# Expert results stored by slot and gathered per token in the next projection, in a two-layer attention and mixture-of-experts kernel

## The edit

In layer 0 a new `route_two` ranks the experts of a token and keeps two ranks per token. It puts slots in one global numbering, so that 32 one-hot rows (16 token tiles by 2 ranks) replace 128 (16 by 8 experts), and it keeps in SBUF, for each token and rank, its slot (`where`) and its weight (`share`). `experts` with `plain=True` takes the gather indices on VectorE, does not weigh the results, and SyncE stores each pair's results as one plain block at its slots in `placed` (62 tiles of 128 rows, 8.1 MB). `placed` is cleared with zeros during `project_out`. There are no scatters and no accumulators in layer 0. In the second `project`, GpSimd gathers for each group of 512 tokens 8 tiles (4 token tiles by 2 ranks) from `placed` with indirect DMAs, between its splits of the context, and VectorE adds weight times row to x, which stays in SBUF. Layer 1's route and experts are as before.

```diff
-def project(nc, tag, x_sb, c_sb, ctx_sb, va, ident, his, los, srcs, bqk, bv, operands, first=None, acc=None):
+def project(nc, tag, x_sb, c_sb, ctx_sb, va, ident, his, los, srcs, bqk, bv, operands, first=None, placed=None):
...
-        halves = [ctx_sb[:, GT * n:GT * (n + 1), :] for n in range(GROUPS)]
-        raw = m.sb("raw", [P, FC * nw, D]) if acc is not None else ctx_sb
+        terms = [[ctx_sb[:, GT * n:GT * (n + 1), :] for n in range(GROUPS)],
+                 [operands.qs[2 + n // 2][:, GT * (n % 2):GT * (n % 2 + 1), :].bitcast(F32) for n in range(GROUPS)]]
+        raw = m.sb("raw", [P, FC * nw, D]) if placed is not None else ctx_sb
...
-                    else:
-                        sp.dma_start(x, rows(acc[0], g)).then_inc(x_in[g], 16)
-                        sp.dma_start(halves[g], rows(acc[1], g)).then_inc(x_in[g], 16)
...
+                def collect(g):
+
+                    for t in range(GT * g, GT * (g + 1)):
+                        for r in range(RANKS):
+                            pool.indirect_dma_start(
+                                out=terms[r][g][:, t - GT * g, :], out_offset=None, in_=placed[0],
+                                in_offset=bass.IndirectOffsetOnAxis(ap=placed[2][:, NT * r + t:NT * r + t + 1], axis=0)
+                                ).then_inc(x_in[g], 16)
+
                 for b in range(B):
                     u, i = b % 2, b // 2
+                    if first is None and (b == 1 or b % 2 == 0 and b >= 2):
+                        collect(b // 2)
...
-                    dve.wait_ge(x_in[g], 16 if first is not None else 32)
+                    dve.wait_ge(x_in[g], 16 if first is not None else 16 * RANKS * GT)
                     if first is None:
-                        x = x_sb[:, GT * g:GT * (g + 1), :]
-                        dve.tensor_tensor(x, x, halves[g], ALU.add).then_inc(summed, 1)
-                        dve.wait_ge(summed, g + 1)
+                        for r in range(RANKS):
+                            for t in range(GT * g, GT * (g + 1)):
+                                dve.scalar_tensor_tensor(out=x_sb[:, t, :], in0=terms[r][g][:, t - GT * g, :],
+                                                         scalar=placed[1][:, r, t:t + 1], in1=x_sb[:, t, :],
+                                                         op0=ALU.mult, op1=ALU.add).then_inc(summed, 1)
+                            dve.wait_ge(summed, GT * (RANKS * g + r + 1))
...
+            @block.gpsimd
+            def _(pool):
+                pool.memset(zeros[:], 0.0).then_inc(zeroed, 1)
+
+            @block.sync
+            def _(sp):
+                sp.wait_ge(zeroed, 1)
+                for n in range(0, PLACES, PLACES // 2):
+                    sp.dma_start(placed[n:n + PLACES // 2].rearrange("n p d -> p n d"),
+                                 zeros[:].to_broadcast([P, PLACES // 2, D])).then_inc(cleared, 16)
...
+RANKS = 2
+COLS2 = 2 * (RANKS * T // PAIR + NE - 1) + 4
+PLACES = 2 * (RANKS * T // PAIR + NE - 1 + T // PAIR)
...
+def route_two(nc, tag, x_sb, ident, tables, weights, rows, router, share, where, cleared):
...
+                for g in range(GROUPS):
+                    n = NT // GROUPS
+                    sp.wait_ge(xn_made, n * (g + 1))
+                    sp.dma_start(rows[g * n * P:(g + 1) * n * P].rearrange("(n p) d -> p n d", p=P),
+                                 xn[:, n * g:n * (g + 1), :]).then_inc(rows_out, 16)
+                weights.load(sp, 1)
+                sp.wait_ge(rows_out, 16 * GROUPS)
+                sp.wait_ge(cleared, 32)
...
+                act.wait_ge(consts, 10)
+                act.wait_ge(hi_made, 1)
+                act.activation(kind[:, :, 0, :], hot_hi[:], ACT.Copy, scale=lane1[:, 0:1]).then_inc(kinds_made, 1)
...
+                pe.wait_ge(masked, 1)
+                pe.wait_ge(consts, 10)
+                pe.matmul(pcount[:, 0:NT, :], tril[:], M[:], start=True, stop=False, skip_group_check=True)
+                for t in range(NT):
+                    done = pe.matmul(pcount[:, t + 1:NT + 1, :], allone[:],
+                                     bc(M[:, t, :].unsqueeze(1), [P, NT - t, NE]), start=False, stop=(t == NT - 1),
+                                     skip_group_check=True)
+                done.then_inc(counted, 1)
+
+                pe.wait_ge(kinds_made, 2)
+                for i in range(SEL):
+                    pe.wait_ge(lo_made, i + 1)
+                    done = pe.matmul(ptab[:], hot_lo[:, i, :], kind[:, i], start=(i == 0), stop=(i == SEL - 1))
+                done.then_inc(tab_mm, 1)
...
+                do(dve.tensor_reduce(rank[:], ahead[:], AXX, ALU.add))
+                dve.tensor_scalar(M[:], rank[:], float(RANKS), None, ALU.is_lt).then_inc(masked, 1)
+
+                for r in range(RANKS):
+                    chain.step(dve.tensor_scalar(sel[:, r], rank[:], float(r), None, ALU.is_equal))
+
+                dve.wait_ge(counted, 1)
+                do(dve.tensor_scalar(tables.pairs[:, 2, :], pcount[:, NT, :], PAIR - 1.0, float(PAIR), ALU.add, ALU.max))
+                do(dve.tensor_scalar(tables.pairs[:, 0, :], tables.pairs[:, 2, :], 8, None, ALU.arith_shift_right))
+                do(dve.tensor_copy(cnt[:], tables.pairs[:, 0, :]))
+                do(dve.tensor_tensor(spread[:], bc(cnt[:].unsqueeze(1), [P, NE, NE]), before[:], ALU.mult))
+                do(dve.tensor_reduce(first[:], spread[:], AXX, ALU.add))
+                do(dve.scalar_tensor_tensor(out=slot[:], in0=bc(first[:].unsqueeze(1), [P, NT, NE]), scalar=float(PAIR),
+                                            in1=pcount[:, 0:NT, :], op0=ALU.mult, op1=ALU.add))
+                do(dve.tensor_tensor(prod[:], sel[:], bc(slot[:].unsqueeze(1), [P, RANKS, NT, NE]), ALU.mult))
+                do(dve.tensor_reduce(part[:, 0, :].rearrange("p (r t) -> p r t", r=RANKS), prod[:], AXX, ALU.add))
+                do(dve.tensor_copy(where[:], part[:, 0, :]))
+                chain.step(dve.tensor_scalar(parti[:, 0], where[:], P - 1, None, ALU.bitwise_and))
+                do(dve.tensor_scalar(parti[:, 1], where[:], 7, None, ALU.arith_shift_right))
+                do(dve.tensor_copy(part[:], parti[:]))
+                dve.tensor_tensor(hot_hi[:], bc(lanes[:, 0:COLS2].unsqueeze(1), [P, SEL, COLS2]),
+                                  bc(part[:, 1, :].unsqueeze(2), [P, SEL, COLS2]), ALU.is_equal).then_inc(hi_made, 1)
+                dve.wait_ge(hi_made, 1)
+                dve.tensor_tensor(kind[:, :, 1, :], hot_hi[:], bc(tiles[:].unsqueeze(2), [P, SEL, COLS2]),
+                                  ALU.mult).then_inc(kinds_made, 1)
+                for i in range(SEL):
+                    dve.tensor_scalar(hot_lo[:, i, :], lanes16[:], part[:, 0, i:i + 1], None, ALU.is_equal).then_inc(lo_made, 1)
+
+                do(dve.tensor_copy(tables.pairs[:, 1, :], first[:]))
+                do(dve.tensor_tensor(last[:], first[:], cnt[:], ALU.add))
+                do(dve.tensor_scalar(tables.pairs[:, 2, :], last[:], -1.0, None, ALU.add))
+
+                dve.wait_ge(from_exp, 1)
+                do(dve.tensor_tensor(prod[:], sel[:], bc(V[:].unsqueeze(1), [P, RANKS, NT, NE]), ALU.mult))
+                do(dve.tensor_reduce(share[:], prod[:], AXX, ALU.add))
+                do(dve.tensor_tensor(top[:], share[:, 0, :], share[:, 1, :], ALU.add))
+                do(dve.reciprocal(top[:], top[:]))
+                do(dve.tensor_tensor(share[:], share[:], bc(top[:].unsqueeze(1), [P, RANKS, NT]), ALU.mult))
+
+                dve.wait_ge(tab_mm, 1)
+                do(dve.tensor_reduce(found[:], ptab[:].rearrange("p k c -> p c k"), AXX, ALU.add))
+                do(dve.tensor_scalar(tables.gather[:, 0:COLS2], found[:], -1.0, 0.0, ALU.add, ALU.max))
...
+                if plain:
+                    def store(q):
+                        sp.wait_ge(y_out, 2 * q + 2)
+                        sp.sem_inc(sent, 1)
+                        sp.dma_start(acc[0][bass.ds(2 * q, 2)].rearrange("n p d -> p n d"), ys[:]).then_inc(stored, 16)
+
+                    def opening(e, q):
+                        if e >= 1:
+                            store(q - 1)
+                        if e + 2 < NE:
+                            weights.load(sp, e + 2)
+
+                    sp.dma_start(spot[:], tables.gather[:, 0:1]).then_inc(stored, 16)
+                    each(sp, lambda e, q: store(q - 1), opening=opening)
+                    end = last_pair(sp, NE - 1)
+                    store(end)
+                    sp.wait_ge(stored, 16 * end + 32)
+                    sp.sem_inc(sent, 1)
+                else:
+                    for e in range(2, NE):
+                        weights.load(sp, e)
...
+                def fetch(q):
+
+                    settle(g_index, q + 1)
+                    for t in range(2):
+                        pool.indirect_dma_start(out=xg[:, t, :], out_offset=None, in_=rows,
```

(102 more changed lines are left out.)

134 lines of the change are left out of this document (added).

## What the kernel has to compute

```python
x = x + L0_xattn(layernorm(x), ctx, ctx)      # with output projection
x = x + L0_ffn(layernorm(x))                  # E = 8, TOPK = 2, inner 256
x = x + L1_xattn(layernorm(x), ctx, ctx)      # no output projection
x = x + L1_ffn(layernorm(x))                  # E = 8, 1 to 6 experts a token, inner 672

def L0_ffn(h):
    logits = h @ router_weight.T
    top_logits, top_idx = top_k(logits, 2)
    scores = softmax(top_logits)
    out = 0
    for e in range(8):
        gate, up = split(h @ w1[e].T)
        out += combine[:, e:e+1] * ((silu(gate) * up) @ w2[e].T)
```

## Baseline

| | us |
|---|---|
| median of three runs | 1172.14 |
| lowest and highest | 1157.8, 1173.93 |
| the profiled execution | 1170.93 (span 1169.1, granted clock 0.835) |
| PE, DVE, ACT, POOL busy in the span | 893.4, 708.8, 517.7, 405.0 |
| first experts' indirect adding scatters (L1260, `m0experts`) | 40, 63.8 busy on POOL, mean 1.596 |

### Its profile

One profiled execution on the slowest core, in us unless ns is written; L12 is line 12 of the kernel. 1 busy time (PEld: TensorE's weight loads), 2 busy tenths in 40 slices (PEclk: granted clock), 3 DMA queues, 4 the chain that ended last, 5 costly groups with the idle time before them and its releaser, 6 DMA issues. The chain is left out here.

```text
span 1169.1 us, 21316 instructions
## 1 busy us (share of the span) xinstructions
PE 893.4 (76%) x7144; PEld 783.1 (67%) x7144; DVE 708.8 (61%) x1602; ACT 517.7 (44%) x1216; POOL 405.0 (35%) x447
## 2 busy tenths in 40 slices
PE   6879998743467676167799987436999999999995
PEld 5766654732457665167566646325999999999995
DVE  6777871778344434176658838684566566566553
ACT  4526664232333232044156664314455456456442
POOL 3130000109366666421001011182445445445444
PEclk9959996755697989678659995557999999999998
DMA  9777810430244544398678407201443442442223
GB/s 246 236 124 111 116 14 1 154 126 1 55 90 104 105 84 68 48 224 197 134 102 110 57 2 228 70 1 43 98 110 49 111 112 47 114 113 47 40 41 41
DMA packets 78717, 110.31 MB, mean 94 GB/s; under 512 B 9901, under 2 KB 67885, under 8 KB 76333
## 3 DMA queue, kind: packets, MB, share of 16 engines
q1 hardware_dynamic: 59692, 83.09, 30.6%
q0 software_dynamic: 18944, 26.23, 13.9%
HBM read 66.56 MB, written 36.04 MB: 88 GB/s over the span
## 5 line engine op out<-in xcount | busy, mean ns | idle before, releaser
L205 PE MATMUL m1experts_pg<-m1experts_xh,m_gh 128*128 128x256 f32 x616 | 174.8, 284 | 7.8 <-DVE m1experts_xl L1415 4.2
L207 PE MATMUL m1experts_pg<-m1experts_xl,m_gh 128*128 128x256 f32 x616 | 172.9, 281 | 0.0
L206 PE MATMUL m1experts_pg<-m1experts_xh,m_gl 128*128 128x256 f32 x616 | 172.9, 281 | 0.0
L1260 POOL DMA_INDIRECT out<-m1experts_ys,m1experts_sidx x56 | 90.7, 1620 | 122.2 <-DMA out<-m1experts_ys,m1experts_sidx 93.2
L205 PEld LDWEIGHTS m1experts_pg<-m1experts_xh,m_gh 128*128 128x128 f32 x616 | 116.8, 190 | 11.1 <-DVE m1experts_xl L1415 6.0
L207 PEld LDWEIGHTS m1experts_pg<-m1experts_xl,m_gh 128*128 128x128 f32 x616 | 116.8, 190 | 0.0
L206 PEld LDWEIGHTS m1experts_pg<-m1experts_xh,m_gl 128*128 128x128 f32 x616 | 116.8, 190 | 0.0
L635 DVE TENSOR_REDUCE a1attend_mx<-a1attend_sc 128x2 f32<-128x512 f32 x128 | 79.5, 684 | 22.9 <-PE a1attend_sc L565 22.9
L1369 ACT ACTIVATE m1experts_sg<-m1experts_pg 128x256 f32<-128x256 f32 x140 | 53.5, 382 | 87.0 <-PE m1experts_pg L207 77.8
L635 DVE TENSOR_REDUCE a0attend_mx<-a0attend_sc 128x2 f32<-128x512 f32 x128 | 79.5, 684 | 18.6 <-PE a0attend_sc L565 18.6
L1428 DVE TENSOR_TENSOR m1experts_hl<-m1experts_hf,m1experts_hh 128x256 fp32r<-128x256 f32 x140 | 59.3, 424 | 50.9 <-ACT m1experts_hh L1376 50.9
(11 more groups left out here) (378 smaller groups left out, 2578.7 us busy)
## 6 DMA issues: line engine op xcount, KB each, us to landing
m_graw<-in_gu SPq DMA_DIRECT2D x8, 1344.0 KB, 6.2
m_draw<-in_dn SPq DMA_DIRECT2D x8, 640.0 KB, 7.7
m_graw<-in_gu SPq DMA_DIRECT2D x8, 512.0 KB, 3.9
a0heads_qs<-qh SPq DMA_DIRECT2D x24, 128.0 KB, 4.2
a0heads_ks<-kh SPq DMA_DIRECT2D x24, 128.0 KB, 7.1
a1heads_qs<-qh SPq DMA_DIRECT2D x24, 128.0 KB, 4.2
a1heads_ks<-kh SPq DMA_DIRECT2D x24, 128.0 KB, 7.2
acc<-m0route_zeros SPq DMA_DIRECT2D x1, 2176.0 KB, 11.2
```

The lines of the kernel that those rows point to most:

```text
L205: pe.matmul(out, lh, rh, start=start and a == 0, stop=False)
L206: pe.matmul(out, ll, rh, start=False, stop=False)
L207: last = pe.matmul(out, lh, rl, start=False, stop=stop and a == n - 1)
L1260: pool.indirect_dma_start(out=acc[t % len(acc)], out_offset=bass.IndirectOffsetOnAxis(ap=sidx[:, t:t + 1], axis=0), in_=ys[:, t, :], in_of ...
```

## Expected

The prediction took VectorE to bound the route and GpSimd the first experts, with the second projection's DMA engines already 84% busy. Its terms add: 1172 - 25 (route) - 52 (experts) + 15 (projection) = 1110 us, range 1085 to 1136.

## On the chip

Run time went down by 4.0%.

| | before | after |
|---|---|---|
| median of the runs, us | 1166.87 (4 runs, 1157.8 to 1173.93) | 1118.55 (4 runs, 1116.19 to 1120.02) |
| ratio, 95% interval | | 0.9601 (0.9553 to 0.9649) |
| profiled execution, us (span) | 1170.93 (1169.1) | 1116.19 (1114.4) |
| POOL busy, us | 405.0 | 330.4 |

The kernel is 4.0% faster, 48 us by the medians. The landmarks are starts of instructions: the maximum of the logits in the first route, the first gather of the first experts, the first context split of the second projection, and the first maximum of the second attention.

A forecast was written before the change was run, and what follows sets the result against it.

The forecast's parts named there:

- that term: First experts: GpSimd's gathers and scatters bound the stage; without the scatters a gather-transpose loop is left, 52 us less.
- The pair: First experts: one pair without scatters takes 6.4 us: 4.2 issue to transposes, 0.7 transposes, about 1.5 index and semaphores.
- The start and the changes of expert: First experts: about 10 us on top of the 128 us of 20 pairs.
- The route: First route, logits to found table: VectorE bounds it at 49 us, and fewer one-hot elements make it 25 us less.
- The chain from the maximum to the table: First route: the new chain, with 32 one-hots of 128 columns and no scan over tiles, takes 24 us.
- the zeros: Output projection: 8.1 MB of zeros, written while DMA is idle, should be done when the route's loads begin.
- The projection: Second projection: GpSimd's gathers and VectorE's larger sums make it worse, 15 us added.
- the first group: Second projection: the first group comes 9 us later.
- the later rounds: Second projection: rounds after the first group stretch by a few more us.
- eight gathers: Second projection: GpSimd issues 8 gathers per group before the context splits, about 1.3 us each, given as 10.6 us.
- its DMA engines were 84% busy: Second projection: the stage's DMA engines are already 84% busy, so it can't catch up.
- The slower way: Projection loses 80 us as gathers and sums serialise; gather latency keeps experts at 9 us a pair: 1222 us; slower, chance 0.02.

## Afterwards

### Why the prediction was right, and where its terms were off

The prediction was 1110 us, with 1085 to 1136 as its range, and the kernel took 1118.55 us. The signs of its three terms were right.

- **The main cause.** Most of the gain is in the first experts, whose stage went from 196.0 to 152.4 us, and 34.7 of these 43.6 us come from the adding scatters that left GpSimd's stream. Putting them back, with everything else new, brought the stage to 187.1 us and the kernel from 1118.55 to 1154.42 us. The prediction had said that GpSimd bounds the stage with two gathers and two scatters for each pair, and that a loop of gather and transposes is left. Both hold: with the scatters back the next gather follows the last scatter after 0.3 us, in the kernel before GpSimd waited for the transposes in only 3 pairs, and without the scatters GpSimd idles about 3.9 us of a 6.15 us pair, waiting for the transposes. Two further gathers for each pair, which put as many indirect DMAs back as the scatters had been, cost 6.8 us of stage and nothing that the medians show (1119.37 us). Scatters of zeros, free of VectorE's result, gave back 25.4 us, of which 10.8 lie in the stage's tail; the two waits that tie GpSimd and VectorE to each other over the result made up the other 9.3.
- **The size of that term: 52 us foreseen, 43.6 measured.** The pair was put at 6.4 us and took 6.75 on average, from 6.0 to 7.8. In the pairs of 6.15 us the loop of gather and transposes is as foreseen (4.55 us from issue to transposes for 4.2, 1.6 us from there to the next gather for 2.2). Eight pairs took 7.0 us or more; VectorE splits the next expert's weights in four of these and in three shorter ones, so the splits don't explain them, and what does stays open. The start and the changes of expert were put at 10 us, but 152.4 less 20 pairs of 6.75 leaves 17.4 us, since the tail alone, from the last gathers to the next stage, is 11.1 us. The prediction also took 190 us for a stage that lasts 196.0 up to the next one's first instruction: it foresaw 138 us where 152.4 came, 14.4 too short, and the 6 us at the other end hid part of that, by luck.
- **The route: 25 us foreseen, 31.1 measured.** The term was right in kind and too small. The chain from the maximum to the table was put at 24 us and took 19.5; the 32 one-hots of 128 lanes are 5.3 us of it. That this chain bounds the stage is read from the rows and was not tested by a run. The prediction also had the zeros written by the time the route's loads begin. They weren't: the first load is issued at 221.3 us, and the later of the two writes lands 25.7 us after its issue, at about 228. No cost of it can be told from the noise. The new stage reaches its first gather in 21.6 us, the old one in 52.7.
- **The projection: 15 us foreseen, 19.1 measured.** The prediction had the first group come 9 us later and the later rounds stretch by a few more, 6 in its sum. TensorE's first transposes came 8.1 us later in the stage (22.2 us for 14.1); the next two groups stretched by 4.3 and 7.1 us, and the last gave 0.4 back. So the later rounds were the mis-sized part, 11.0 us for 6. The way from rows to transposes sets the stage: TensorE's waits for normalised rows grew from 11.7 to 32.1 us. The gathers delay it (the first sum began at 14.1 us of the stage in place of 7.5), and the sums lengthen it: put at 2 us more for each group, they are 3.4 to 4.6 us against 1.2 to 1.5 before. The prediction's eight gathers of about 1.3 us make 10.4 us and not its 10.6; they took 10.0.
- **Why the projection can't catch up stays open.** The prediction's reason was that its DMA engines were 84% busy. Their mean share was 0.64 after, and 0.39 up to the first transposes, where 8.1 us were lost, so full DMA engines didn't cause that delay. But they were full (share 1.01) from the second group's transposes to the third's, where 7.1 us were lost, and there VectorE waited 2.2 us for rows whose last gather had been issued 8.1 us earlier. Before, they were as full (0.98) in that stretch, which took 12.3 us then and 19.4 after. No run separates this.
- **Two delays that hide each other.** With plain loads in place of the gathers, of the wrong rows but of the same bytes, the stage took 84.6 us; with one addition in place of eight weighted sums 91.6 us (which is within what this stage repeats, 90.7 to 94.9); and before the change, with neither, 74.3 us. Undoing the sums alone gains nothing clear while the gathers are there.
- **The sum.** The terms foreseen come to a gain of 62 us net, from a kernel of 1172. By the profiles the three terms make 55.6 us, and the stages that the change hardly touches took 0.8 back (+2.6 and -1.8). By the medians it is 48 us; the profiled run of before, 1170.93 us, lies near the top of its runs (1157.8 to 1173.93), and so does the 1172 that the prediction started from.
- **The slower way did not occur.** It put the gather's latency as the limit at 9 us for each pair, and the projection at 80 us more. The loop of the gather and the transposes is the limit, but at 6.75 us a pair. The projection lost 19.1 us.

What stays open: with the scatters put back the experts stage was still 8.8 us shorter than before the change. The copy of the gather indices on GpSimd, moved back alone, lengthens the stage by 3.4 us at most, as it mostly hides in GpSimd's idle time. Beside the scatters it looks dearer: in the kernel before, it made the way from the second scatter to the next gather 2.61 us in place of 1.88, enough for the 8.8 us, but no run tried the two together. The granted clock wasn't separated either. It rose from 0.83 to 0.90 in this stage, in which the same 804 matmuls got 8.3 us shorter, and it was 0.86 with the scatters back.

In this trace an indirect gather of 128 rows of 1 KB shows 0.94 us on GpSimd, while its data land 3.2 us (median) after its issue. The Trainium skill, Perfetto Trace Analysis, section "DMA Instruction — SWDGE (GPSIMD)", says that the row's end is the end of the descriptor generation and not of the data movement. The trace agrees, as the data land 2.3 us after the row ends: the loop must be summed with the 4.55 us from issue to transposes, not with the row's 0.94 us. The Trainium skill, DMA: Bandwidth & Descriptors, section "SWDGE vs HWDGE vs iDMA", ties accumulating transfers to GpSimd, and plain ones may go elsewhere. By that rule the change had to remove the accumulation to get the results off GpSimd; no run here tried an accumulating transfer from another engine. Here SyncE's plain store of 256 KB lands in 2.7 us (median) and costs VectorE one wait, of 2.6 us, in the whole stage.

### What to carry to other kernels

An engine's stream that also feeds the loop (here GpSimd with the gathers) is best compared with the loop's own latency: what lengthens it past that is paid for, and what fits into its idle time is almost free (two scatters cost 35 us over 20 pairs, two more gathers 7 us, most of it at the stage's end). When work is moved out of one stage, look at who holds it in the next: the gathers and weighted sums took back 19 of 75 us. Where two delays lie side by side on one path, undo both before judging either, since each hides part of the other.

### What was not expected of the hardware

- An adding scatter of 128 rows of 1 KB takes GpSimd 1.6 us, whether it sends results or zeros; a gather of the same size takes 0.94 to 1.04 us.
- Four weighted additions of 256 columns on VectorE took 1.67 to 1.69 us in some places of the projection and 2.0 to 3.1 us in others. In the kernel after and in the one with plain loads in place of the gathers, all eleven sets of four that took 2.0 us or more overlap a context split of GpSimd (a cast of 0.6 us and a subtraction of 1.3 us; one set, with plain loads, took 3.1 us from 433.86 us on, with a split beginning at 433.91), and none of the other five does by more than 0.3 us. Beside GpSimd's gathers the sets kept to 1.67 us. The traces show that the two go together; no run moved the splits.
- Clearing 8.1 MB during the output projection, two writes of 3968 KB that land 20.2 us (median) after issue, cost nothing that could be told from the noise: the route's maximum came 2.6 us later than before in the profile after, but at 246.2 us, as before (246.0), in a run whose kernel differs from the one after only behind that point (one addition in the projection).
